# Cross-attention and channel mixing, rewritten: x loaded by token only, normalised and turned on the chip, with new splits and orders

### Which function is being tuned?

```python
def block(x, ctx, mask, W, b, W_r, W_k, W_v, mu_r, mu_k):   # x (32,256,256), ctx (32,77,256)
    xn = layernorm(x)                      # over the last axis, eps 1e-5
    xp, yp = relu(xn @ W.T + b), relu(ctx @ W.T + b)
    s = where(mask, -inf, xp @ yp.T)
    x = x + softmax(s) @ ctx
    z = layernorm(x)
    zp = shift_down_by_one_token(z)        # zero for token 0
    r = sigmoid((mu_r*z + (1-mu_r)*zp) @ W_r.T)
    k = relu((mu_k*z + (1-mu_k)*zp) @ W_k.T) ** 2
    return x + r * (k @ W_v.T)             # all float32
```

### What does the change do?

x comes by token only, one dense block per batch; `x_feat`, `w_rows` and the weight-sum and mean-row machinery go. VectorE or ScalarE normalises x (`xn1`), TensorE turns it, and the projection reads `xT` (batch 0, plain) or its two parts made from PSUM (batches 1 to 3, three passes). The context projection and all four key channel products are plain; r and value keep three passes. The bias enters in the relu. Mask rows enter the scores by one matmul per batch. The batch order becomes 0, 2, 1, 3, the banks are assigned anew, and every engine gets a new order.

```diff
-PLAIN_K, PLAIN_R = (0, 2, 3), ()
-SPLIT_NORM = (0, 2)
+SPLIT_X, SPLIT_K, SPLIT_R, SPLIT_V = (1, 2, 3), (), (0, 1, 2, 3), (0, 1, 2, 3)
...
+            sp.dma_start(x[:, tiles(0)], x_tok[0]).then_inc(x0_loaded, 16)
+            sp.dma_start(w[:, XP], w_in[XP]).then_inc(wx_loaded, 16)
+            sp.dma_start(yT_cols[:, :], y_feat).then_inc(yT_loaded, 16)
+            sp.dma_start(x[:, tiles(1)], x_tok[1]).then_inc(x1_loaded, 16)
+            sp.dma_start(x[:, tiles(2)], x_tok[2]).then_inc(x2_loaded, 16)
             sp.dma_start(y[:, :, :], y_tok).then_inc(y_loaded, 16)
+            sp.dma_start(x[:, tiles(3)], x_tok[3]).then_inc(x3_loaded, 16)
+            sp.dma_start(w[:, WK], w_in[WK]).then_inc(wk_loaded, 16)
+            sp.dma_start(w[:, WR], w_in[WR]).then_inc(wr_loaded, 16)
+            sp.dma_start(w[:, WV], w_in[WV]).then_inc(wv_loaded, 16)
...
+            def copy_xT(b):                                   # ACT
+                return act.activation(xT[:, b], by_chunk(xT_bank[b]), ACT.Copy)
+            def xT_high(b):                                   # ACT
+                return act.activation(xT_hi[:, b], by_chunk(xT_bank[b]), ACT.Copy)
+            def relu_x(b, e):                                 # ACT, once DVE
+                return act.activation(xp[:, e, b * L:(b + 1) * L], by_chunk(u_bank[b])[:, e], ACT.Relu,
+                                      bias=cols[:, BIAS, e:e + 1])
+            def norm1(b, t):                                  # DVE six tiles, ACT two
+                g = TB * b + t
+                return dve.tensor_scalar(xn1[:, g, :], x[:, g, :], mv1[:, g, 0:1], rstd1[:, g:g + 1], ALU.subtract, ALU.mult)
+            def xT_low(b):                                    # DVE
+                return dve.tensor_tensor(xT_lo[:, b], by_chunk(xT_bank[b]), xT_hi[:, b].bitcast(F32), ALU.subtract)
...
+            # VectorE's order begins
+            dve.wait_ge(x0_loaded, 16)
+            stats1(0, 1).then_inc(bn1_ready, 1)
+            stats1(0, 0).then_inc(bn1_ready, 1)
...
+            add_eps1(0).then_inc(ve1_ready, 1)
+            dve.wait_ge(mask_loaded, 16)
+            prepare_mask().then_inc(mask_ready, 1)
+            dve.wait_ge(rstd1_ready, 1)
+            shift1_of(0).then_inc(shift1_ready, 1)
+            norm1(0, 1).then_inc(xn1_ready_dve, 1)
+            dve.wait_ge(wx_loaded, 16)
+            weight_high(XP).then_inc(wx_hi_ready, 1)
+            dve.wait_ge(x1_loaded, 16)
+            stats1(1, 1).then_inc(bn1_ready, 1)
...
+            # TensorE
+            def project_keys(e):
+                for c in range(C):
+                    i = pe.matmul(yp_bank[e][:, 0:NB * K], w[:, XP, c, e * P:(e + 1) * P], yT[:, c], start=(c == 0), stop=(c == C - 1))
+                return i
+            def turn_x(b, t):
+                for c in range(C):
+                    i = pe.transpose(by_chunk(xT_bank[b])[:, c, t * P:(t + 1) * P], xn1[:, TB * b + t, c * P:(c + 1) * P], ident[:, :])
+                return i
+            def mask_scores(b):
+                row = mask_row[:, b * K:(b + 1) * K].unsqueeze(1).to_broadcast([1, TB, K])
+                return pe.matmul(sc_bank[b][:, 0:TB * K], ones[:, :], row, start=True, stop=False)
...
+            mask_scores(0)
+            pe.wait_ge(wx_loaded, 16)
+            pe.wait_ge(yT_loaded, 16)
+            project_keys(1).then_inc(yp_done, 1)
+            pe.wait_ge(xn1_ready_dve, 1)
+            turn_x(0, 1).then_inc(xT_done, 1)
+            pe.wait_ge(xn1_ready_act, 1)
+            turn_x(0, 0).then_inc(xT_done, 1)
+            project_keys(0).then_inc(yp_done, 1)
+            pe.wait_ge(xT_ready, 1)
+            project_x(0).then_inc(u_done, 1)
...
```

More of the change, by code:

```diff
@@ L126, in build_program @@
[L126 to L135, removed]
@@ L143, in build_program @@
[L143 to L152, removed]
@@ L161, in build_program @@
[L161 to L176, removed]
+        def by_chunk(b):
+            return b[:, :].rearrange("p (c l) -> p c l", c=C)
@@ new lines, in build_program @@
+        x0_loaded = sem("x0_loaded")
+        wx_loaded = sem("wx_loaded")
+        yT_loaded = sem("yT_loaded")
+        x1_loaded = sem("x1_loaded")
+        x2_loaded = sem("x2_loaded")
+        y_loaded = sem("y_loaded")
+        x3_loaded = sem("x3_loaded")
+        wk_loaded = sem("wk_loaded")
+        wr_loaded = sem("wr_loaded")
+        wv_loaded = sem("wv_loaded")
+        mask_loaded = sem("mask_loaded")
+        stored = sem("stored")
+        zeros_ready = sem("zeros_ready")
+        ident_ready = sem("ident_ready")
@@ new lines, in build_program @@
+        neg_half_ready = sem("neg_half_ready")
+        ones_ready = sem("ones_ready")
+        table_loaded = sem("table_loaded")
+        warmed = sem("warmed")
+        bn1_ready = sem("bn1_ready")
+        mv1_ready = sem("mv1_ready")
+        ve1_ready = sem("ve1_ready")
+        mask_ready = sem("mask_ready")
+        rstd1_ready = sem("rstd1_ready")
+        yp_done = sem("yp_done")
+        shift1_ready = sem("shift1_ready")
+        xn1_ready_dve = sem("xn1_ready_dve")
+        xn1_ready_act = sem("xn1_ready_act")
@@ new lines, in build_program @@
+        wx_hi_ready = sem("wx_hi_ready")
+        xT_done = sem("xT_done")
+        wx_lo_ready = sem("wx_lo_ready")
+        xT_ready = sem("xT_ready")
+        yp_ready = sem("yp_ready")
+        rest_mu_ready = sem("rest_mu_ready")
+        u_done = sem("u_done")
+        xp_ready_act = sem("xp_ready_act")
+        xT_hi_ready = sem("xT_hi_ready")
+        sc_done = sem("sc_done")
+        xT_lo_ready = sem("xT_lo_ready")
+        max_ready = sem("max_ready")
+        prob_ready = sem("prob_ready")
@@ new lines, in build_program @@
+        wv_hi_ready = sem("wv_hi_ready")
+        wv_lo_ready = sem("wv_lo_ready")
+        xp_ready_dve = sem("xp_ready_dve")
+        probT_done = sem("probT_done")
+        probT_ready_dve = sem("probT_ready_dve")
+        inv_sum_ready = sem("inv_sum_ready")
+        wr_hi_ready = sem("wr_hi_ready")
+        wr_lo_ready = sem("wr_lo_ready")
+        attn_done = sem("attn_done")
+        x1_ready = sem("x1_ready")
+        bn2_ready = sem("bn2_ready")
+        mv2_ready = sem("mv2_ready")
+        probT_ready_act = sem("probT_ready_act")
@@ new lines, in build_program @@
+        ve2_ready = sem("ve2_ready")
+        rstd2_ready = sem("rstd2_ready")
+        shift2_ready = sem("shift2_ready")
+        xn2_ready_dve = sem("xn2_ready_dve")
+        zT_done = sem("zT_done")
+        scaled_ready = sem("scaled_ready")
+        mix_ready = sem("mix_ready")
+        xn2_ready_act = sem("xn2_ready_act")
+        k_done = sem("k_done")
+        mix_hi_ready_act = sem("mix_hi_ready_act")
+        mix_lo_ready_pool = sem("mix_lo_ready_pool")
+        relu_ready = sem("relu_ready")
@@ L200, in _ @@
[L200 to L203, removed]
-            for t in range(T - TB, T):
-                sp.wait_ge(out_ready[NB - 1], t - (T - TB) + 1)
-                sp.dma_start(out[:, t], gated[:, t]).then_inc(stored, 16)
-            sp.wait_ge(stored, 16 * (NB - 1 + TB))
+            sp.dma_start(x[:, tiles(0)], x_tok[0]).then_inc(x0_loaded, 16)
@@ new lines, in exponential, with copy_probT, scale_z @@
+            def exponential(b, t):
+                g = TB * b + t
+                return act.activation(prob[:, g, :], sc_bank[b][:, t * K:(t + 1) * K], ACT.Exp,
+                                      bias=neg_max[:, g:g + 1], accum_out=prob_sum[:, g:g + 1])
+            def copy_probT(b):
+                return act.activation(probT[:, tiles(b)], probT_bank[b][0:K, 0:L].rearrange("k (t p) -> k t p", p=P), ACT.Copy)
+            def scale_z(b, i, c):
+                return act.activation(mix[i][:, b, c], by_chunk(z_bank[b])[:, c], ACT.Copy, scale=cols[:, MU[i], c:c + 1])
@@ new lines, in mix_high, with relu_k, square_k, square_high @@
+            def mix_high(b, i):
+                return act.activation(mix_hi[i][:, b], mix[i][:, b], ACT.Copy)
+            def relu_k(b):
+                return act.activation(k_relu[:, b], by_chunk(k_bank[b]), ACT.Relu)
+            def square_k(b):
+                return act.activation(k_act[:, b], k_relu[:, b], ACT.Square)
+            def square_high(b):
+                return act.activation(k_hi[:, b], k_relu[:, b], ACT.Square)
+            def tanh_r(b):
+                return act.activation(th[:, tiles(b)], by_tile(r_bank[b]), ACT.Tanh, scale=0.5)
@@ L356, in exponentials @@
-            def exponentials(b):
-                act.wait_ge(exp_bias_ready, b + 1)
-                for t in range(TB):
-                    g = TB * b + t
-                    act.activation(prob[:, g, :], sc_bank[b][:, t * K:(t + 1) * K], ACT.Exp, scale=rstd1[:, g:g + 1],
-                                   bias=exp_bias[:, g:g + 1], accum_out=prob_sum[:, g:g + 1]).then_inc(prob_ready, 1)
-            def copy_probT(b):
-                act.wait_ge(probT_done, b + 1)
-                act.activation(probT[:, tiles(b)],
```

(189 more changed lines are left out.)

1101 lines of the change are left out of this document (507 added, 594 removed).

### What did one profiled run look like?

How to read it: one execution, slowest core, us unless ns; L and a number is a source line. 1 busy time by engine, 2 the same in 40 slices (tenths; PEclk the granted TensorE clock), 3 DMA queues, 4 the chain that set the end, 5 groups by cost and what they waited for, 6 DMA issues and landing times.

```text
span 65.1 us, 1301 instructions; the slowest of 8 cores (59.7 to 65.1 us)
## 1 busy us (share of the span) xinstructions
PE 53.1 (82%) x303; PEld 43.9 (67%) x304; DVE 42.1 (65%) x121; ACT 30.3 (47%) x76; POOL 31.3 (48%) x51
## 2 busy tenths in 40 slices
PE   0999914999589999998999999997979999994000
PEld 0334904988378899685896789995859899983000
DVE  2320337033888389999849918989695999998400
ACT  0912073346115365036959907965929569600000
POOL 4959248904329887562200770887910525207000
PEclk9999998569999999999655579999999999999955
DMA  0678889899960000000000000000000000044491
GB/s 0 174 244 117 244 227 110 160 351 266 341 237 20 10 0 5 0 0 5 0 0 0 0 0 0 10 0 5 0 0 0 0 0 0 0 161 161 154 152 26
DMA packets 2895, 5.17 MB, mean 80 GB/s; under 512 B 379, under 2 KB 635, under 8 KB 2888
## 3 DMA queue, kind: packets, MB, share of 16 engines
q1 hardware_dynamic: 2824, 5.09, 30.3%
q0 software_dynamic: 64, 0.00, 0.1%
HBM read 4.04 MB, written 1.05 MB: 78 GB/s over the span
## 4 chain that ended last, share of the span: by engine, by line
PE 46%; DMA 17%; DVE 9%; issue 8%; SPq 6%; POOL 4%; DVEq 2%; ACT 1%; POOLq 0%; ACTq 0%
DMA x<-x_tok 17%; PE bank L825 11%; PE bank L778 7%; PE bank L711 5%; PE bank L713 4%; PE bank L712 4%; PE bank L794 4%; PE bank L808 3%; PE bank L741 3%; POOL rstd L254 3%; DVE xn L556 2%; DVE x L535 2%; PE bank L776 1%; DVEq L58 1%; PE bank L786 1%
## 5 line engine op out<-in xcount | busy, mean ns | idle before, releaser
L270 POOL TENSOR_TENSOR mix_r_lo<-mix_r,mix_r_hi 128x512 fp32r<-128x512 f32 x3 | 3.8, 1275 | 10.2 <-ACT mix_r_hi L387 5.4
L485 DVE BATCH_NORM_STATS2 bn<-x 128x6 f32<-128x256 f32 x8 | 3.0, 418 | 7.2 <-DMA x<-x_tok 7.1
L825 PE MATMUL bank<-mix_k,w 128*128 128x256 f32 x24 | 7.2, 464 | 0.1
L825 PEld LDWEIGHTS bank<-mix_k,w 128*128 128x128 f32 x24 | 5.5, 237 | 1.3 <-issue 0.4
L778 PE MATMUL bank<-yp,xp 128*128 128x77 f32 x32 | 6.2, 323 | 0.0
L869 PE MATMUL bank<-zeros 128*128 128x512 bf16 x10 | 4.4, 626 | 1.7 <-POOL zeros L211 1.7
L236 POOL TENSOR_TENSOR mv<-ve,half 128x2 f32<-128x2 f32 x4 | 3.0, 739 | 4.6 <-DVE ve L496 4.6
L778 PEld LDWEIGHTS bank<-yp,xp 128*128 128x128 f32 x32 | 4.9, 218 | 0.4
L382 ACT ACTIVATE mix_k<-bank,cols 128x256 f32<-128x256 f32 x8 | 3.4, 471 | 3.2 <-PE bank L808 3.2
L225 POOL TENSOR_TENSOR xT_lo<-xT,xT_hi 128x512 fp32r<-128x512 f32 x3 | 3.8, 1270 | 2.1 <-DVE ve L496 2.1
L276 POOL TENSOR_TENSOR k_lo<-k_act,k_hi 128x512 fp32r<-128x512 f32 x3 | 3.9, 1297 | 1.9 <-DVE k_act L580 1.9
(11 more groups left out here) (110 smaller groups left out, 149.5 us busy)
## 6 DMA issues: line engine op xcount, KB each, us to landing
w<-w_in SPq DMA_DIRECT2D x4, 256.0 KB, 10.3
xT<-x_feat SPq DMA_DIRECT2D x4, 256.0 KB, 9.2
x<-x_tok SPq DMA_DIRECT2D x4, 256.0 KB, 10.7
out<-xp SPq DMA_DIRECT2D x3, 256.0 KB, 3.5
yT<-y_feat SPq DMA_DIRECT2D x1, 308.0 KB, 7.0
y<-y_tok SPq DMA_DIRECT2D x1, 308.0 KB
w_nat<-w_rows SPq DMA_DIRECT2D x1, 256.0 KB, 6.0
out<-xp SPq DMA_DIRECT2D x2, 128.0 KB, 3.5
```

The lines of the kernel that those rows point to most:

```text
L825: i = pe.matmul(o, w[:, WK, c, q], mix[K_][:, b, c], start=(c == 0), stop=(c == C - 1))
```

### How fast was the old version?

| | before |
|---|---|
| time, median of 3 runs | 68.02 us (67.49 to 68.26) |
| profiled execution: span of its slowest core (all cores 59.7 to 65.1) | 65.1 us |
| PE, PEld busy | 53.1, 43.9 us |
| DVE, ACT, POOL busy | 42.1, 30.3, 31.3 us |
| HBM read, written | 4.04, 1.05 MB |
| granted clock, the slowest core's mean | 0.897 |

### What was predicted before the run?

The prediction took TensorE as nearest to a limit in the kernel before, behind a slow start. From 68.0 us, minus 5 for earlier scores, plus 1 for VectorE interleaving, it summed to 64.0 and forecast 63.8 us, range 60.3 to 67.3.

### Faster or slower?

The kernel now needs 16.9% less time.

The rewritten kernel takes 56.41 us (median; the kernel before beside it 67.7 us), a ratio of 0.831 with a 95% interval of 0.825 to 0.838. That is 11.3 us less, where 4.2 us less was forecast and 60.3 us was the low end. In some executions one die shows a lower clock and takes longer; the ratios compare executions without this, the medians are over all.

What follows compares the result with a forecast made beforehand.

Steps and rivals of the forecast that it cites:

- 5 us gained up to the first scores: Head: batch 0's tokens land at 4.5 us, scores begin near 13 us instead of 18.15, 5 us earlier.
- 1 us lost behind them to a crowded VectorE: Behind the start of scores: VectorE has some 37 us to do and interleaves tightly with TensorE, charged 1 us.
- nothing net for the clock: Whole kernel: gaps in the head can lower the clock, but the kernel before pays that too, so nothing charged.
- slower case: Three batches: norm chain and crowded VectorE make TensorE wait some 2 us in each, giving 69.5 us; slower by over 1% 0.14.
- fewer bytes: Loads: about 2.7 MB instead of 4.0, so the loads should end about 4 us sooner.
- a mask that no longer waits: Head: the mask needs only its own small load, instead of standing on VectorE behind statistics that wait for batch 2.
- the longer chain of steps: Head: batch 0's statistics, power, normalisation, transposes, PSUM copy, projection and relu; normalised tiles near 8 us, scores near 13.
- stays near 42 us: VectorE's work: about 5 us dropped, 5.4 us added by six normalisations and two low parts, so near 42 us.
- priced a normalisation at its mean before: VectorE: six normalisations counted at 679 ns a tile, within 5.4 us of added work.
- GpSimd becomes lighter: GpSimd gets much lighter, so its 1.3 us subtractions hold up less; no time was given to this.
- a gap in the head: Before, 8 to 12 us was busy for 1.78 us only, and such gaps can lower the clock; nothing net charged.
- About equal work was predicted: TensorE: bias rows, zero fills and key passes go, 16 transposes come; 43 us before, 42 after at full clock.

### Why was the prediction wrong?

The forecast was 63.8 us: 5 us gained up to the first scores, 1 us lost behind them to a crowded VectorE, and nothing net for the clock. (From 68.0 us these terms give 64.0. The 69.5 us of its slower case does not come out of its terms either: three waits of 2 us on top of 64.0 are 70.0.) The direction was right; the measured gain is 11.3 us. In what follows, the head is the time up to the first product of the scores, the body goes from there to TensorE's last product, and the tail is what lies behind it.

**The head: near in size, for part of its reasons.** Predicted were first scores near 13 us, 5 us sooner, from fewer bytes and a mask that no longer waits. They begin at 13.2 to 15.6 us over the cores, against 16.7 to 20.0; the medians, 14.0 and 18.4, lie 4.3 us apart, the slowest cores, 15.58 and 18.27, only 2.7. Fewer bytes are one cause: with five 256 KB loads put back the kernel took 59.77 us instead of 56.41 and the scores began at 17.4 to 18.6 us. The other was in the diff and in no term of the sum: the dense DRAM layout of x. With that layout alone undone the kernel took 59.78 us, and with the dense layout of x and out alone the kernel before fell from 67.75 to 63.37. The mask was a small part: TensorE waited 0.5 us for its row on the slowest core before. The trace before hinted at the layout only weakly: x_tok took longer to land than x_feat of equal size (median 10.7 and 9.2 us), but still does in the dense layout (8.1 and 7.6). The two costs also sum to more than the head's gain (the scores began 4.1 and 3.0 us later by the medians), and with both and wide GpSimd work put back they begin later than in the kernel before (20.8 against 18.4): the longer chain of steps that the prediction named does cost something in the head. The load of batch 0's x also moved from the third place of the queue to the first; no run puts that back.

**The body: wrong, and here the forecast failed.** The step was that VectorE "stays near 42 us" and that its tight interleaving with TensorE costs 1 us. From first score to last product the rewritten kernel needs 35.8 to 36.0 us, where the seven cores of the kernel before that kept the full clock there needed 38.2 to 39.1, so this term is a gain of some 3 us. The sum priced a normalisation at its mean before, 679 ns. That mean was not its cost: in the rewritten kernel it takes 407 ns, and of the six in the mean two took 1.15 and 1.30 us, each ending within 0.2 us of the end of a 1.29 us GpSimd subtraction. GpSimd's busy time fell from 31.3 to 18.7 us, VectorE's to 38.4. The forecast did say that GpSimd becomes lighter, and gave it no time. With GpSimd's wide subtractions cut to two columns in the kernel before, VectorE was busy for 38.1 us instead of 42.1, on the slowest core all six normalisations took 407 to 414 ns, and the three cores that kept the full clock behind the first scores had a body of 36.2 to 36.3 us: 2 to 3 us less, most of this term. Nine wide GpSimd operations added to the rewritten kernel cost 5.6 us and lengthened the body to 39.6 to 40.8 us; with at least as much GpSimd time in 128x2 operations the time was 57.19 us (56.06 to 59.49) and the body 35.8 to 35.9 us on seven cores of eight. So the width counts, not GpSimd's own delay. The Trainium skill, SBUF — State Buffer, section "Who interferes with whom", says that VectorE and GpSimd share one port pair, that "it's an exclusive lock", and that a VectorE instruction with two SBUF inputs contends with a GpSimd instruction that reads SBUF. By that rule the trace agrees: a 128x2 VectorE operation with two SBUF inputs took 157 ns alone, and 0.91 us behind one of the added wide operations, ending 0.02 us after it.

**The clock: wrong.** The step was to charge nothing net, "since before pays it too". Both kernels do not pay alike. In the head, all eight cores of the kernel before show a low clock between 12 and 16 us (0.50 to 0.73), the rewritten kernel's profiled execution shows one on its slowest core alone (0.63 between 8 and 12 us; 1.00 on the others). The prediction set a gap in the head beside the clock of 0.50 at 32 to 36 us; on that core the clock was back at 1.00 from 16 to 28 us, so these are two stretches. Behind the head, the slowest core of before paid again from about 31 to 38 us, where the granted clock was 0.50 to 0.52, the lower of its levels (1.2 of 2.4 GHz); in the 4 us from 28 to 32 us TensorE had been busy for 3.67. That body took 41.0 us, some 2 us more than on its neighbours. The rewritten kernel shows no low clock behind the head on any core. The slowest of eight cores sets the time, and the next one, at the full clock behind its head, had a span of 64.2 us against 65.1, so in this execution the second low stretch explains 0.9 us of the time and not the whole 2. What exactly makes the clock fall was not isolated. It went with wide GpSimd work in one direction (added to the rewritten kernel, it brought a low stretch in the body to six of eight cores) and not in the other: with that work taken out of the kernel before, five cores showed one where one core had, with bodies of up to 40.6 us, and the time was 66.27 us.

**The tail: left out.** From TensorE's last product to the end it is 3.4 us instead of 5.8. In the kernel before a 1.26 us GpSimd residual overlapped VectorE's last one, three stores were issued within 1.3 us, and they landed after 3.5 us; now the last two are issued at 51.94 and 52.80 us, spaced, and land after 1.7. The dense layout shortened the tail of the kernel before by 1.7 us, but undoing it in the rewritten kernel changed the tail by 0.2 us only.

**TensorE's work: about right.** About equal work was predicted, 43 and 42 us. A plain product is 0.43 us in both traces. TensorE's busy time in the body was 36.9 to 37.3 us on the seven cores of before and is 34.4 to 34.6 now. Busy time holds short waits too: with GpSimd's wide work cut and as many products it was 35.8 to 35.9 on the three cores at the full clock. So, as an estimate, less work explains at most some 1.4 us.

**The main cause.** The 11.3 us come mostly from three things that are not TensorE's work. Fewer bytes in front of the first scores are worth 3.4 us (59.77 us with the loads put back). x and out in dense blocks are worth 4.4 us on the kernel before (67.75 to 63.37), and x alone 3.4 us in the rewritten one (59.78). Wide GpSimd operations that no longer hold VectorE are worth 2 to 3 us of the body where the clock stays up, of which the kernel before got some 1.3 us in its time (67.62 to 66.27, medians whose ranges overlap). Taken together, as an estimate from runs of two kernels, 3.4 + 4.4 + 1.3 = 9.1 us. With old layouts, old bytes and wide GpSimd work all put back, the rewritten kernel took 67.99 us against 67.62 for the kernel before. This is no proof that the three are the whole gain: the added GpSimd work cost 5.6 us by itself, more than the kernel before is shown to have paid, and the parts do not match, as the head was 2.4 us longer than before (by the medians of the cores) and the tail 2.2 us shorter (on the slowest cores). What the new orders, the batch order and the new bank plan give by themselves is open; at least the shorter tail comes with them. The old orders were not run with all three improvements.

### What carries over to other kernels?

Before pricing an operation at its mean, look at its shortest instance and at what the other engine was doing during the long ones: here the mean was 1.7 times the cost. Read a changed DRAM layout as a change of time even where bytes and piece size stay the same, above all for the first load, and weigh wide work on GpSimd by what it does to VectorE, not by GpSimd's idle time. On eight cores compare the spread as well as the slowest, and cut an execution at the first and last product of the limiting engine; every term then has a place, the tail too.

### What did the runs show of the hardware?

- Pieces of 2 KB at a stride of 8 KB against the same pieces end to end: the first 256 KB load let VectorE begin at 5.5 to 8.0 us instead of 3.7 to 4.1, over the eight cores. The Trainium skill, DMA: Bandwidth & Descriptors, section "Latency and other measured facts", reports copies that fell from 207 GB/s at a row pitch of 512 KiB to 103 GB/s at 4 MiB, and infers aliasing of memory channels. Whether the same is at work at a pitch of 8 KB no run here shows.
- Old and dense layout of a store differ little when stores are spaced (1.9 to 2.5 against 1.7 to 2.0 us to land), more when they come together at the end (median 3.5 against 2.0 us).
- VectorE's held operations include one of 128x2: 157 ns alone, 0.77 to 0.91 us behind a 128x512 GpSimd subtraction. Statistics over 128x256 kept their 417 ns, and residuals that read PSUM their 470 ns, with nine such subtractions added as without. Two normalisations of 128x256 in the kernel before were held by a 128x512 GpSimd subtraction as well (1.15 and 1.30 us, 0.41 us alone); beside added GpSimd powers of 128x2 they kept their 408 ns.
